# Self-attention of a decoder layer: tiles 1 to 12 in a hardware loop, and another order of the vector work inside a tile

## Chip, cores and metric

One Trainium2 chip, one of its cores. The metric is the time of one execution of the whole layer on the device, in microseconds (us).

## What is computed

A decoder layer on x of shape (4, 512, 512), float32: three residual steps, each on a layer norm of x.

```python
x = x + attn(layernorm(x))    # 16 heads of 32, rotary q and k, causal, window of 128 keys back, W_out, b_out
x = x + xattn(layernorm(x))   # 32 heads of 16 against a context, RMS-normalised q and k
x = x + moe(layernorm(x))     # 64 experts, top 8, capacity 256, SiLU-gated, inner width 192
```

In the first step a token attends to itself and at most 128 tokens before it, so a tile of 128 queries needs the keys of its own tile and of the one before it.

## The kernel before

The kernel has three phases, one after the other: self-attention, cross-attention with the routing, and the experts. Only self-attention is touched. It works on 16 tiles of 128 tokens (`NT = B * T`, four sequences of T = 4 tiles). Each engine has its own program, written out by hand; the engines meet only at semaphores that count up, and each wait is against a constant computed from the tile's number. In the kernel before, `tiles` calls `tile` 16 times in Python, so that every instruction of all 16 tiles is in the program.

Within a tile, heads are taken in four groups `g` of four. A tile's work is a pipeline over three tiles: while tile `at` has its attention done, tile `nxt` is projected to q, k and v and rotated, and `at.ahead(2)` is normalised and transposed. `last` is the tile before, whose output projection and residual are done meanwhile.

What each step is and where it runs:
- TensorE (L587 and its neighbours): `scores` of group g, `turn_prob` (transposes the scaled probabilities of the group before, L557), a projection in two parts (L95 to L97), `turn_heads` (transposes q and k of the group after, L546), and `values` of the group before (L571). `scores` waits for `qT` and `kT` of its group, that is for `take_q` and `take_k`. In group 3 there is also `turn_x` (L500), and the projection is `project_out(last)`.
- VectorE: two maxima (L446); `rotate` (L411, L414), the two products of the rotary embedding; `low_qk` (L421), the low part of q or k as the difference of two SBUF tensors, written to `stack`; `take_prob` (L430); the reciprocal of the row sums (L459); `take_k` (L426); `moments` (L388 to L391) in group 1, `normalise` (L398) in group 2, `low_x` (L403) in group 3; `low_out` and `residual`.
- ScalarE: four exponentials per group (L354), `take_prob` (L337), `take_q` (L333), `high_qk` (L323), the high part of q or k written to `stack`, after `rotate` of GpSimd and ahead of VectorE's `low_qk`; `high_x`, `high_out`, `take_v`.
- GpSimd: scales the group's probabilities with the reciprocals (L300), adds the two products of `rotate` (L287), adds the bias (L291), and computes the reciprocal deviation (L278, L280).
- SyncE: for each tile, stores the result x1, waits until it has landed, and reloads the slot with the tile four further on (L254, L258).

An engine runs its instructions strictly in the order written. VectorE's in group 2 is:

```python
maxima; rotate(nxt, 1); low_qk(nxt, 0); take_prob(at, 1); reciprocal; take_k(at, 3); normalise(at.ahead(2))
```

The expert phase (L1566) already runs most of its 64 steps in a hardware loop: five steps written out, 13 passes of four, and the rest written out, with waits against registers.

Of the kernel before, what the change touches and what calls it, by code (L numbers as in the profile page):

```python
# [16 lines left out]
B, S, D = 4, 512, 512  # L17
T = S // P
NT = B * T
# [81 lines left out]
def self_attention(nc, consts, ident, prefetch, x, w_qkv, w_out, b_out, x1, odd_sum):  # L101
# [4 lines left out]
    with ExitStack() as ctx:  # L106
# [9 lines left out]
        xs = m.sb("x", [P, T, D])  # L116
# [106 lines left out]
        class Tile:  # L223


            def __init__(self, b, t):
                self.b, self.t = b + t // T, t % T
                self.n = self.b * T + self.t

            def k(self, g):  # L230
# [4 lines left out]

            def exists(self):

                return 0 <= self.n < NT

        def tiles(engine, tile):  # L240

            for n in range(NT):
                tile(Tile(0, n))

# [4 lines left out]
        @block.sync  # L251
        def _(sp):
            def load(b, t):
                sp.dma_start(xs[:, t], x[b * T + t]).then_inc(ld_x[t], 16)  # L254

            def store(b, t):
                sp.wait_ge(s_x1b, START + b * T + t + 1)
                sp.dma_start(x1[b * T + t], xs[:, t]).then_inc(st_x[t], 16)  # L258

            sp.dma_start(odd_sum.rearrange("(n p) d -> p n d", p=P),  # L260
                         zero[:].unsqueeze(1).to_broadcast([P, NT, D])).then_inc(st_zero, 16)
            for b in range(B - 1):
                for t in range(T):
                    store(b, t)
                    sp.wait_ge(st_x[t], START + b * 16 + 16)
                    load(b + 1, t)
            for t in range(T):
                store(B - 1, t)
            for t in range(T):
                sp.wait_ge(st_x[t], START + 16 * B)  # L270
            sp.wait_ge(st_zero, 16)

        @block.gpsimd
        def _(pool):
            def deviation(at):
                n, t = at.n, at.t
                pool.wait_ge(s_mv, START + n + 1)
                pool.tensor_tensor(ve[:, t:t + 1], mv[:, t, 1:2], eps[:], ALU.add).then_inc(s_ve, 1)  # L278
                pool.wait_ge(s_ve, START + n + 1)
                pool.tensor_tensor(rstd[:, t:t + 1], ve[:, t:t + 1], half[:], ALU.pow).then_inc(s_rs, 1)  # L280

            def rotate(at, i):
                n = at.n
                pool.wait_ge(s_t, START + 4 * n + 2 * i + 2)
                if n > 0:
                    pool.wait_ge(s_lo, START + 2 * n + i - 1)
                pool.tensor_tensor(rot[:, i], t1[:, i], t2[:, i], ALU.add).then_inc(s_r, 1)  # L287

            def add_bias(at):
                pool.wait_ge(s_x1, START + at.n + 1)  # L290
                pool.tensor_tensor(xs[:, at.t], xs[:, at.t], bias[:], ALU.add).then_inc(s_x1b, 1)  # L291

            def tile(at):
                for g in range(4):
                    if g == 2 and at.ahead(2).exists():
                        deviation(at.ahead(2))
                    if g in (1, 2) and at.ahead(1).exists():
                        rotate(at.ahead(1), g - 1)
                    pool.wait_ge(s_ri, START + at.k(g) + 1)
                    pool.tensor_tensor(prob[:, 4 * g:4 * g + 4, :], prob[:, 4 * g:4 * g + 4, :],  # L300
                                       rinv[:, 4 * g:4 * g + 4].unsqueeze(2).to_broadcast([P, 4, 2 * P]),
                                       ALU.mult).then_inc(s_pn, 1)
                    if g == 3 and at.ahead(-1).exists():
                        add_bias(at.ahead(-1))

            deviation(Tile(0, 0))
            deviation(Tile(0, 1))
            rotate(Tile(0, 0), 0)
            rotate(Tile(0, 0), 1)
            tiles(pool, tile)  # L310
            add_bias(Tile(B - 1, T - 1))

        @block.scalar
        def _(act):
# [30 lines left out]
            def tile(at):  # L345
                last, nxt = at.ahead(-1), at.ahead(1)
                for g in range(4):
                    if g == 1 and last.exists():
                        high_out(last)
                    for p in range(2):  # L350
                        act.wait_ge(s_mx, START + 2 * at.k(g) + p + 1)
                        for i in range(2):
                            h = 4 * g + 2 * p + i
                            act.activation(prob[:, h, :], sc_ps[p][:, i, :], ACT.Exp, bias=nmax[:, h:h + 1],  # L354
                                           accum_out=rsum[:, h:h + 1]).then_inc(s_ex[p], 1)
                    if g > 0:
                        take_prob(at, g - 1)
                    elif last.exists():
                        take_prob(last, 3)
                    if g == 3 and at.ahead(2).exists():  # L360
                        high_x(at.ahead(2))
                    if g < 3:
                        take_q(at, g + 1)
                    if g in (1, 2) and nxt.exists():
                        high_qk(nxt, g - 1)
                    if g == 3 and nxt.exists():
                        take_q(nxt, 0)
                        take_v(nxt)

# [11 lines left out]
        def _(dve):  # L381
# [58 lines left out]
            def tile(at):  # L440
                last, nxt = at.ahead(-1), at.ahead(1)
                for g in range(4):
                    for p in range(2):
                        dve.wait_ge(s_sc[p], START + at.k(g) + 1)
                        h = 4 * g + 2 * p
                        dve.tensor_reduce(nmax[:, h:h + 2], sc_ps[p][:], AX.X, ALU.max, negate=True).then_inc(s_mx, 1)  # L446
                    if g in (1, 2) and nxt.exists():
                        rotate(nxt, g - 1)
                    if g == 1 and last.exists():
                        low_out(last)  # L450
                    if g in (2, 3) and nxt.exists():
                        low_qk(nxt, g - 2)
                    if g > 0:
                        take_prob(at, g - 1)
                    elif last.exists():
                        take_prob(last, 3)
                    for i in range(2):
                        dve.wait_ge(s_ex[i], START + 2 * at.k(g) + 2)
                    dve.reciprocal(rinv[:, 4 * g:4 * g + 4], rsum[:, 4 * g:4 * g + 4]).then_inc(s_ri, 1)  # L459
                    if g < 3:  # L460
                        take_k(at, g + 1)
                    elif nxt.exists():
                        take_k(nxt, 0)
                    if g == 1 and at.ahead(2).exists():
                        moments(at.ahead(2))
                    if g == 2 and at.ahead(2).exists():
                        normalise(at.ahead(2))
                    if g == 3 and at.ahead(2).exists():
                        low_x(at.ahead(2))
                    if g == 3 and last.exists():  # L470
                        residual(last)

# [19 lines left out]
        def _(pe):  # L492
# [27 lines left out]
            def project_out(at, part=range(C)):  # L520
                n = at.n
                if part[0] == 0:
                    pe.wait_ge(s_oh, START + n + 1)
                    pe.wait_ge(s_ol, START + n + 1)
                    k_read = 4 * (n + 3)
                    if n + 2 >= NT:
                        k_read = 4 * NT
                        pe.wait_ge(s_x1, START + n)
                    pe.wait_ge(s_t, START + k_read)
                last = product(pe, pr_ps[1][:], lambda c: oTh[:, c], lambda c: oTl[:, c], lambda c: oh[:, c],  # L530
                               lambda c: ol[:, c], C, part)
                if part[-1] == C - 1:
                    last.then_inc(s_op, 1)

            def turn_heads(at, g):
                n, k = at.n, at.k(g)
                for i in range(2):
                    if g == 0:
                        pe.wait_ge(s_hi, START + 2 * n + i + 1)
                        pe.wait_ge(s_lo, START + 2 * n + i + 1)  # L540
                    if k > 0:
                        pe.wait_ge((s_qe, s_ke)[i], START + k)
                        if k > 1:
                            pe.wait_ge(s_pe[i], START + k - 1)
                    for j in range(4):
                        done = pe.transpose(tn_ps[i][0:3 * D1, j, :], stack[:, at.t % 2, i, 4 * g + j, :].bitcast(F32),  # L546
# [3 lines left out]
            def turn_prob(at, g):  # L550
                k = at.k(g)
                pe.wait_ge(s_pn, START + k + 1)
                heads_read = min(k + 2, 4 * NT)
                for i in range(2):
                    pe.wait_ge((s_qe, s_ke)[i], START + heads_read)
                    for j in range(4):
# [18 lines left out]
            def scores(at, g):  # L575
# [2 lines left out]
                pe.wait_ge(s_qe, START + k + 1)  # L578
                pe.wait_ge(s_ke, START + k + 1)
                for p in range(2):  # L580
                    if k > 0:
                        pe.wait_ge(s_ex[p], START + 2 * k)
                    pe.matmul(sc_ps[p][:], identb[:], mask[:, kind].unsqueeze(1).to_broadcast([P, 2, 2 * P]), start=True,
                              stop=False)
# [1293 lines left out]
```

## Time and profile before

| | |
|---|---|
| Time, median of 3 runs | 1621.8 us (1621.71 to 1624.14) |
| Time of the profiled execution | 1621.8 us, span in the profile 1620.0 us |
| Busy of the span: TensorE, VectorE, ScalarE, GpSimd | 1403.3, 1026.3, 972.0, 759.5 us |
| Granted TensorE clock, mean of the span | 0.944 of full speed |
| Chain that ended last: TensorE's share | 30% |

The span runs from the first to the last instruction. A busy time counts instructions that do work; waits, branches and register instructions are not in it. Self-attention lasts until about 450 us of the span.

### The profile page before, as it was taken

What the parts mean: (1) busy time and instruction counts of PE and PEld (TensorE: products, weight loads), DVE (VectorE), ACT (ScalarE), POOL (GpSimd) and SP (SyncE); (2) the same over time, 40 slices, a digit from 0 to 9 for tenths busy, and PEclk for the clock granted to TensorE, in tenths of its full rate; (3) what the DMA queues carried; (4) which work ended last, traced back from release to release, by engine and by line L of the source; (5) the groups of instructions that cost most, each with busy time, mean ns of one, the idle gap of its engine ahead of it and who ended that gap; (6) DMA issues with size and microseconds to landing.
All of it is one profiled execution on the core that took longest, in us unless ns stands there. A gap on an engine that the chain in (4) does not pass through costs nothing. (4 is left out here: it accounts for less than half of the span.)

```text
span 1620.0 us, 27999 instructions
## 1 busy us (share of the span) xinstructions
PE 1403.3 (87%) x9603; PEld 1035.6 (64%) x9603; DVE 1026.3 (63%) x2044; ACT 972.0 (60%) x1969; POOL 759.5 (47%) x492
## 2 busy tenths in 40 slices
PE   3999999999867578988998878749999999999990
PEld 2777877777645334444444423238999999999980
DVE  4677676776535324343434568747888888888870
ACT  3666565665523346744754766527777777777760
POOL 2445454454400126334533600024777777777762
PEclk9999999999979889989999998859999999999995
DMA  9000000000022783680690491267999999999977
GB/s 335 2 20 21 27 14 28 15 27 21 8 94 69 125 135 69 109 187 29 110 203 27 95 139 44 65 195 207 297 297 298 296 299 298 297 294 290 303 154 129
DMA packets 133108, 229.78 MB, mean 142 GB/s; under 512 B 17865, under 2 KB 51145, under 8 KB 132496
## 3 DMA queue, kind: packets, MB, share of 16 engines
q1 hardware_dynamic: 103184, 154.98, 35.5%
q0 software_dynamic: 29248, 72.53, 20.0%
q8 instruction: 58, 0.95, 0.2%
q10 hardware_dynamic: 576, 0.98, 0.2%
q14 instruction: 42, 0.34, 0.1%
HBM read 163.78 MB, written 71.83 MB: 145 GB/s over the span
## 5 line engine op out<-in xcount | busy, mean ns | idle before, releaser
L1035 ACT ACTIVATE shared<-xa_ring 128x1024 f32<-128x1024 f32 x256 | 247.0, 1031 | 94.8 <-PE xa_ring L1435 94.6
L997 POOL TENSOR_TENSOR shared<-shared,xa_half 128x32 f32<-128x32 f32 x24 | 130.3, 5428 | 251.7 <-DVE shared L1158 251.7
L1602 POOL DMA_INDIRECT ex_xg<-xn,token x128 | 173.9, 1359 | 81.1 <-issue 61.5
L354 ACT ACTIVATE sa_prob<-sa_sc_ps,sa_nmax 128x256 f32<-128x256 f32 x256 | 117.8, 472 | 93.5 <-DVE sa_nmax L446 93.5
L300 POOL TENSOR_TENSOR sa_prob<-sa_prob,sa_rinv 128x1024 f32<-128x1024 f32 x64 | 121.1, 1893 | 95.6 <-DVE sa_rinv L459 95.6
L95 PE MATMUL ex_ba<-ex_xh,ex_wh 128*128 128x256 f32 x512 | 150.7, 294 | 3.7 <-DVE ex_xl L1716 3.7
L97 PE MATMUL ex_ba<-ex_xh,ex_wl 128*128 128x256 f32 x512 | 145.9, 285 | 0.0
L96 PE MATMUL ex_ba<-ex_xl,ex_wh 128*128 128x256 f32 x512 | 145.8, 285 | 0.0
L1447 PE MATMUL xa_out<-shared 128*17 128x512 f32 x1024 | 140.3, 621 | 0.5 <-ACT shared L1035 0.4
L1703 DVE TENSOR_TENSOR ex_wl<-shared,ex_wh 128x1024 fp32r<-128x1024 f32 (+1 forms) x128 | 116.9, 955 | 36.3 <-ACT ex_wh L1646 36.3
L1435 PE MATMUL xa_ring<-xa_qT,xa_kT 48*128 48x512 f32 x512 | 103.8, 473 | 12.8 <-ACT shared L1035 8.2
L1613 POOL DMA_INDIRECT out_dram<-ex_y,target x64 | 103.0, 1609 | 23.1 <-issue 23.1
L1613 POOL DMA_INDIRECT odd_sum<-ex_y,target x64 | 102.8, 1606 | 22.5 <-issue 19.2
L95 PEld LDWEIGHTS ex_ba<-ex_xh,ex_wh 128*128 128x128 f32 x512 | 98.6, 193 | 19.5 <-issue 19.5
L1646 ACT ACTIVATE ex_wh<-shared 128x1024 fp32r<-128x1024 f32 (+1 forms) x128 | 100.2, 831 | 17.1 <-PEq L1553 17.1
L446 DVE TENSOR_REDUCE sa_nmax<-sa_sc_ps 128x2 f32<-128x512 f32 x128 | 82.5, 686 | 27.1 <-PE sa_sc_ps L587 27.1
L96 PEld LDWEIGHTS ex_ba<-ex_xl,ex_wh 128*128 128x128 f32 x512 | 99.1, 193 | 0.0
L97 PEld LDWEIGHTS ex_ba<-ex_xh,ex_wl 128*128 128x128 f32 x512 | 98.9, 193 | 0.0
L287 POOL TENSOR_TENSOR sa_rot<-sa_t 128x512 f32<-128x512 f32 x32 | 47.0, 1467 | 97.5 <-DVE sa_t L414 97.5
L426 DVE CAST sa_kT<-sa_tn_ps 96x512 fp32r<-96x512 f32 x64 | 44.0, 687 | 73.8 <-PE sa_tn_ps L546 73.8
L1661 ACT ACTIVATE ex_sg<-ex_ba 128x256 f32<-128x256 f32 x64 | 24.5, 383 | 107.5 <-PE ex_bb L97 107.5
L1716 DVE TENSOR_TENSOR ex_xl<-ex_bx,ex_xh 128x512 fp32r<-128x512 f32 x128 | 82.5, 686 | 8.1 <-ACT ex_xh L1657 6.1
(223 smaller groups left out, 3929.6 us busy)
## 6 DMA issues: line engine op xcount, KB each, us to landing
shared<-in_L_ffn_gate_proj_dram SPq DMA_DIRECT2D x64, 384.0 KB, 5.8
shared<-in_L_ffn_up_proj_dram SPq DMA_DIRECT2D x64, 384.0 KB, 7.7
turned<-stage SPq DMA_DIRECT2D x64, 256.0 KB, 2.8
shared<-in_L_ffn_down_proj_dram SPq DMA_DIRECT2D x64, 256.0 KB, 5.1
xa_kT<-turned SPq DMA_DIRECT2D x96, 128.0 KB, 8.9
xa_qT<-turned SPq DMA_DIRECT2D x96, 128.0 KB, 11.5
shared<-in_L_ffn_down_proj_dram SPq DMA_DIRECT2D x64, 128.0 KB, 6.6
sa_x<-in_x_dram SPq DMA_DIRECT2D x16, 256.0 KB, 2.7
```

The lines of the kernel that those rows point to most:

```text
L95: pe.matmul(out, hi_l(c), hi_r(c), start=(c == 0), stop=False)
L96: pe.matmul(out, hi_l(c), lo_r(c), start=False, stop=False)
L97: last = pe.matmul(out, lo_l(c), hi_r(c), start=False, stop=(stop and c == chunks - 1))
L300: pool.tensor_tensor(prob[:, 4 * g:4 * g + 4, :], prob[:, 4 * g:4 * g + 4, :], rinv[:, 4 * g:4 * g + 4].unsqueeze(2).to_broadcast([P, 4, 2 ...
L354: act.activation(prob[:, h, :], sc_ps[p][:, i, :], ACT.Exp, bias=nmax[:, h:h + 1], accum_out=rsum[:, h:h + 1]).then_inc(s_ex[p], 1)
L997: pool.tensor_tensor(power[:, i], ms[:, i], half[:], ALU.pow).then_inc(s_pw, 1)
L1035: act.activation(prob[:, w % 2, 2 * i:2 * i + 2, :], ring[i][:], ACT.Exp, scale=D2 ** -0.5).then_inc(s_ex[i], 1)
L1435: last = pe.matmul(ring[u][:, i, :], kT[half, pair, kt * P:(kt + 1) * P], qT[half, pair, :], start=True, stop=True)
L1447: last = pe.matmul(out_ps[32 * i:32 * i + D2 + 1, :], v[:, b % 2, kt, 4 * g + i, :], prob[:, w % 2, i, :], start=(kt == 0), stop=(kt == T ...
L1602: pool.indirect_dma_start(out=xg[:, e % RING, j, :], out_offset=None, in_=xn3, in_offset=bass.IndirectOffsetOnAxis(token[:, at:at + 1], 0))\
L1613: pool.indirect_dma_start(out=odd_sum if e % 2 else out, out_offset=bass.IndirectOffsetOnAxis(target[:, at:at + 1], 0), in_=y[:, e % RING, ...
L1703: dve.tensor_tensor(lo, src, hi.bitcast(F32), ALU.subtract).then_inc(s_wl, 1)
```

## The change

`tiles` now calls tile 0, a hardware loop of three passes with four tiles each (tiles 1 to 12), and tiles 13 to 15. In the loop the tile's number is an expression of the loop's register, and with it every semaphore threshold of the four compute engines and SyncE, and the addresses of x and x1. Functions that asked for the number's value take a register as "exists". Beside this, steps change places within a tile: on GpSimd `rotate` comes after the scaling of its group; on ScalarE `high_qk(nxt, 0)` moves from the end of group 1 to group 2, ahead of `take_q`, and `high_qk(nxt, 1)` from the end of group 2 to the start of group 3; on VectorE `take_prob` comes ahead of `rotate`, `low_qk(nxt, 0)` goes behind the reciprocal of group 2, and `take_k` goes behind `moments`, `normalise` and `low_x`.

```diff
             def __init__(self, b, t):
-                self.b, self.t = b + t // T, t % T
+                self.b, self.t = (b + t // T if t // T else b), t % T
...
-                return 0 <= self.n < NT
+                return not isinstance(self.n, int) or 0 <= self.n < NT
 
         def tiles(engine, tile):
 
-            for n in range(NT):
-                tile(Tile(0, n))
+            tile(Tile(0, 0))
+            with engine.Fori(0, B - 1) as b:
+                for i in range(1, T + 1):
+                    tile(Tile(b, i))
+            for i in range(1, T):
+                tile(Tile(B - 1, i))
...
             def load(b, t):
-                sp.dma_start(xs[:, t], x[b * T + t]).then_inc(ld_x[t], 16)
+                sp.dma_start(xs[:, t], x[bass.ds(b * T + t, 1), :, :].rearrange("a p d -> (a p) d")).then_inc(ld_x[t], 16)
...
-            for b in range(B - 1):
+            with sp.Fori(0, B - 1) as b:
...
# GpSimd, tile
                     if g == 2 and at.ahead(2).exists():
                         deviation(at.ahead(2))
-                    if g in (1, 2) and at.ahead(1).exists():
-                        rotate(at.ahead(1), g - 1)
                     pool.wait_ge(s_ri, START + at.k(g) + 1)
...
                                        ALU.mult).then_inc(s_pn, 1)
+                    if g in (1, 2) and at.ahead(1).exists():
+                        rotate(at.ahead(1), g - 1)
# ScalarE, tile
                     if g == 1 and last.exists():
                         high_out(last)
+                    if g == 3 and nxt.exists():
+                        high_qk(nxt, 1)
...
                         take_prob(last, 3)
+                    if g == 2 and nxt.exists():
+                        high_qk(nxt, 0)
                     if g == 3 and at.ahead(2).exists():
                         high_x(at.ahead(2))
                     if g < 3:
                         take_q(at, g + 1)
-                    if g in (1, 2) and nxt.exists():
-                        high_qk(nxt, g - 1)
-                    if g == 3 and nxt.exists():
+                    elif nxt.exists():
                         take_q(nxt, 0)
                         take_v(nxt)
# VectorE, tile
-                    if g in (1, 2) and nxt.exists():
-                        rotate(nxt, g - 1)
                     if g == 1 and last.exists():
                         low_out(last)
-                    if g in (2, 3) and nxt.exists():
-                        low_qk(nxt, g - 2)
                     if g > 0:
                         take_prob(at, g - 1)
                     elif last.exists():
                         take_prob(last, 3)
+                    if g in (1, 2) and nxt.exists():
+                        rotate(nxt, g - 1)
+                    if g == 3 and nxt.exists():
+                        low_qk(nxt, 1)
                     for i in range(2):
                         dve.wait_ge(s_ex[i], START + 2 * at.k(g) + 2)
                     dve.reciprocal(rinv[:, 4 * g:4 * g + 4], rsum[:, 4 * g:4 * g + 4]).then_inc(s_ri, 1)
-                    if g < 3:
-                        take_k(at, g + 1)
-                    elif nxt.exists():
-                        take_k(nxt, 0)
+                    if g == 2 and nxt.exists():
+                        low_qk(nxt, 0)
                     if g == 1 and at.ahead(2).exists():
                         moments(at.ahead(2))
                     if g == 2 and at.ahead(2).exists():
                         normalise(at.ahead(2))
                     if g == 3 and at.ahead(2).exists():
                         low_x(at.ahead(2))
+                    if g < 3:
+                        take_k(at, g + 1)
+                    elif nxt.exists():
+                        take_k(nxt, 0)
```

The rest of the diff lets the tests `n > 0`, `k > 0`, `k > 1`, `n + 2 >= NT` and `min(k + 2, 4 * NT)` of TensorE's and GpSimd's waits pass with a register; in the loop the general branch of each is taken. `store` has its address written as `load` has.

## Rows read from the trace of the kernel before

**Rows 1.** Stretches of one steady tile: busy us and instructions of each engine, clock.
```profile
core 0: us, PE busy (x) PEld busy (x) DVE busy (x) ACT busy (x) POOL busy (x), PEclk, DMA share, GB/s
200.18:206.48 6.30, 6.30 (x54) 4.86 (x51) 4.92 (x9) 4.55 (x12) 3.07 (x2) 1.00 0.01 3
206.48:212.79 6.31, 6.31 (x54) 4.87 (x51) 5.31 (x12) 3.96 (x11) 3.92 (x5) 1.00 0.00 0
...
sum 25.40, PE 25.40 PEld 20.06 DVE 18.22 ACT 15.51 POOL 12.47; mean PE 6.35 PEld 5.01 DVE 4.56 ACT 3.88 POOL 3.12
```

**Rows 2.** Timeline, TensorE: start, us, engine, line, operation, out<-in.
```profile
207.42 1.04 PE L557 MATMUL sa_tn_ps<-ident,sa_prob 128*128 128x128 f32 x8
...
212.79 0.39 PE L583 MATMUL sa_sc_ps<-sa_mask,sa_identb 128*128 128x512 bf16 x1
```

**Rows 3.** Timeline, VectorE, group 2 of that tile.
```profile
209.55 0.68 DVE L421 TENSOR_TENSOR sa_stack<-sa_rot,sa_stack 128x512 fp32r<-128x512 f32 x1
...
210.75 0.17 DVE L459 RECIPROCAL sa_rinv<-sa_rsum 128x4 f32<-128x4 f32 x1
211.63 0.69 DVE L426 CAST sa_kT<-sa_tn_ps 96x512 fp32r<-96x512 f32 x1 [0.71 <-PE sa_tn_ps L546]
212.23 1.26 DVE L398 TENSOR_SCALAR sa_xn<-sa_x,sa_mv,sa_rstd 128x512 f32<-128x512 f32 x1
```

**Rows 4.** Timeline, ScalarE, groups 2 and 3.
```profile
209.68 0.61 ACT L337 ACTIVATE sa_pT<-sa_tn_ps 128x512 f32<-128x512 f32 x1
...
211.58 1.05 ACT L323 ACTIVATE sa_stack<-sa_rot 128x1024 fp32r<-128x1024 f32 x1
214.17 0.47 ACT L354 ACTIVATE sa_prob<-sa_sc_ps,sa_nmax 128x256 f32<-128x256 f32 x1 [1.55 <-DVE sa_nmax L446]
```

**Rows 5.** Timeline, GpSimd, group 2.
```profile
209.71 1.65 POOL L287 TENSOR_TENSOR sa_rot<-sa_t 128x512 f32<-128x512 f32 x1 [1.92 <-DVE sa_t L414]
211.32 1.89 POOL L300 TENSOR_TENSOR sa_prob<-sa_prob,sa_rinv 128x1024 f32<-128x1024 f32 x1
```

**Rows 6.** Timeline, VectorE and GpSimd, group 1.
```profile
204.44 0.17 DVE L459 RECIPROCAL sa_rinv<-sa_rsum 128x4 f32<-128x4 f32 x1
204.69 1.89 POOL L300 TENSOR_TENSOR sa_prob<-sa_prob,sa_rinv 128x1024 f32<-128x1024 f32 x1
...
205.93 0.68 DVE L388 BATCH_NORM_STATS2 sa_st<-sa_x 128x6 f32<-128x512 f32 x1
...
206.72 0.17 DVE L391 BATCH_NORM_AGGREGATE sa_mv<-sa_st 128x2 f32<-128x6 f32 x1
```

**Rows 7.** Timeline, before the first tile: GpSimd and VectorE at once.
```profile
38.68 1.52 POOL L287 TENSOR_TENSOR sa_rot<-sa_t 128x512 f32<-128x512 f32 x1 [1.58 <-DVE sa_t L414]
38.97 1.78 DVE L421 TENSOR_TENSOR sa_stack<-sa_rot,sa_stack 128x512 fp32r<-128x512 f32 x1
```

**Rows 8.** Timeline, cross-attention: GpSimd and VectorE at once.
```profile
705.28 5.43 POOL L997 TENSOR_TENSOR shared<-shared,xa_half 128x32 f32<-128x32 f32 x1 [11.78 <-DVE shared L1158]
...
707.17 0.42 DVE L1209 TENSOR_TENSOR stage<-stage,xa_scaled 128x256 f32<-128x256 f32 x1
```

**Rows 9.** Chain that ended last, expert phase: TensorE's transposes, first and last of 62.
```profile
1104.84 0.87 PE ex_bx L1762 x8
...
1566.40 0.87 PE ex_bx L1762 x8
```

**Rows 10.** Timeline, ScalarE in the expert phase: a written-out and a looped step.
```profile
1112.44 0.38 ACT L1661 ACTIVATE ex_sg<-ex_ba 128x256 f32<-128x256 f32 x1 [1.58 <-PE ex_bb L97]
...
1399.97 0.38 ACT L1661 ACTIVATE ex_sg<-ex_ba 128x256 f32<-128x256 f32 x1 [1.59 <-PE ex_bb L97]
```

**Rows 11.** Timeline, SyncE's queue: a store and the load behind it.
```profile
221.47 0.32 SPq L258 DMA_DIRECT2D x<-sa_x  x1
223.49 0.33 SPq L254 DMA_DIRECT2D sa_x<-in_x_dram  x1
```

**Rows 12.** The one-column copy of `moments`: shortest, median and longest ns.
```profile
L390 DVE COPY sa_gate<-sa_st x16: 152/154/156, 24.5 to 384.6; 128x1 f32<-128x1 f32 x16
```

More of the change, by code:

```diff
@@ L253, in load @@
             def load(b, t):
-                sp.dma_start(xs[:, t], x[b * T + t]).then_inc(ld_x[t], 16)
+                sp.dma_start(xs[:, t], x[bass.ds(b * T + t, 1), :, :].rearrange("a p d -> (a p) d")).then_inc(ld_x[t], 16)
             def store(b, t):
                 sp.wait_ge(s_x1b, START + b * T + t + 1)
-                sp.dma_start(x1[b * T + t], xs[:, t]).then_inc(st_x[t], 16)
+                sp.dma_start(x1[bass.ds(b * T + t, 1), :, :].rearrange("a p d -> (a p) d"), xs[:, t]).then_inc(st_x[t], 16)
             sp.dma_start(odd_sum.rearrange("(n p) d -> p n d", p=P),
                          zero[:].unsqueeze(1).to_broadcast([P, NT, D])).then_inc(st_zero, 16)
-            for b in range(B - 1):
+            with sp.Fori(0, B - 1) as b:
                 for t in range(T):
@@ L284, in rotate @@
                 pool.wait_ge(s_t, START + 4 * n + 2 * i + 2)
-                if n > 0:
+                if not isinstance(n, int) or n > 0:
                     pool.wait_ge(s_lo, START + 2 * n + i - 1)
@@ L525, in project_out @@
                     k_read = 4 * (n + 3)
-                    if n + 2 >= NT:
+                    if isinstance(n, int) and n + 2 >= NT:
                         k_read = 4 * NT
@@ L540, in turn_heads @@
                         pe.wait_ge(s_lo, START + 2 * n + i + 1)
-                    if k > 0:
+                    if not isinstance(k, int) or k > 0:
                         pe.wait_ge((s_qe, s_ke)[i], START + k)
-                        if k > 1:
+                        if not isinstance(k, int) or k > 1:
                             pe.wait_ge(s_pe[i], START + k - 1)
@@ L552, in turn_prob @@
                 pe.wait_ge(s_pn, START + k + 1)
-                heads_read = min(k + 2, 4 * NT)
+                heads_read = k + 2
+                if isinstance(k, int):
+                    heads_read = min(heads_read, 4 * NT)
                 for i in range(2):
@@ L580, in scores @@
                 for p in range(2):
-                    if k > 0:
+                    if not isinstance(k, int) or k > 0:
                         pe.wait_ge(s_ex[p], START + 2 * k)
```

## The prediction

> **What bounds the kernel now.** I read the page first (its busy shares), then the stretches of one tile of self-attention, the only phase that the diff touches, and then each engine's timeline in that tile. The phase runs 16 tiles of 128 tokens, and a tile is four groups of four heads. [rows 1]: the four groups of a steady tile take 25.40 us and TensorE is busy in all of it, at a granted clock of 1.00; the other engines are busy 18.22, 15.51 and 12.47 us. TensorE is the bound and has no gap, so nothing done earlier by another engine shortens a steady tile. A step made later lengthens it by whatever exceeds its slack. What counts is what each TensorE step waits for, and how long before it that is ready. The clock stays at the same level in this phase, so no step is repriced by it.
>
> I take the tile whose group 1 starts at 200.18, and write times on its clock. Group 2 starts at 206.48, group 3 at 212.79 [rows 1, 2]. `scores` of group 3 waits for ScalarE's `take_q` and VectorE's `take_k` of that group. Now `take_k` ends at 211.63 + 0.69 = 212.32 [rows 3], 0.47 us ahead of the scores. That slack is the thin place.
>
> **The change: the order.** In group 2 VectorE did two maxima, `rotate`, `low_qk(nxt, 0)`, `take_prob`, reciprocal, `take_k`, `normalise`. The new order is two maxima, `take_prob`, `rotate`, reciprocal, `low_qk(nxt, 0)`, `normalise`, `take_k`. So `take_k` now stands behind two instructions, and the first of them waits for ScalarE's `high_qk(nxt, 0)`, which is itself moved from an earlier group's end to this group, behind `take_prob`. Step by step, with hand-offs of 0.08 us (VectorE's reciprocal of group 1 ends at 204.61, GpSimd starts at 204.69 [rows 6]) and VectorE instructions 0.60 us apart [rows 3]:
> - `take_prob` needs TensorE's transposes, which end at 207.42 + 1.04 = 208.46 [rows 2], so it starts at 208.54; the two `rotate` products at 209.14 and 209.74, the reciprocal at 210.34 to 210.51. That is 0.41 earlier than the 210.75 of now [rows 3], and worth nothing, as the scaled probabilities are next needed at 213.73 or later.
> - GpSimd scales `prob` at once (it no longer does its `rotate` first): 210.59 to 212.48, at 1.89 us [rows 5]. Its `rotate` then follows.
> - ScalarE: `take_prob` from 209.68 for 0.61 as now, then `high_qk(nxt, 0)`, 1.05 us [rows 4]: about 210.20 to 211.25. Its input is there by then: GpSimd's `rotate(nxt, 0)` starts when its scaling ends, 204.69 + 1.89 = 206.58, and takes 1.65 at most [rows 5, 6].
> - VectorE's `low_qk(nxt, 0)` may start at 211.33. But it reads two SBUF operands while GpSimd is inside its scaling. [rows 7] has the case: a `low_qk` started at 38.97 beside a GpSimd add that ended at 40.20, took 1.78 us instead of 0.68, and ended at 40.75, 0.55 after GpSimd's. I take the same here: 212.48 + 0.55 = 213.03.
> - GpSimd's `rotate` was waiting. Beside a `low_qk` that ended at 210.23 it ended at 211.36, 1.13 later [rows 3, 5]. Here: 213.03 + 1.13 = 214.16.
> - `normalise` meets that `rotate`. Now it starts at 212.23 beside a scaling that ends at 211.32 + 1.89 = 213.21 and ends itself at 213.49, 0.28 later [rows 3, 5]. Here: 214.16 + 0.28 = 214.44.
> - `take_k`, 0.69, starting 0.04 before that end as its successor does now: to 215.09, and the scores of group 3 at 215.17 in place of 212.79. TensorE stands still for 2.38 us.
>
> The Trainium skill, SBUF — State Buffer, § SBUF: two separate sides, says that VectorE, with two SBUF inputs or in a two-port mode, and GpSimd take a shared port pair as an exclusive lock for a whole instruction. By that rule low_qk, rotate and normalise follow one another as in the sum above; [rows 7] agrees with 1.78 us, while [rows 8] has a two-input subtraction or product of 0.42 us inside a GpSimd power of 5.43 us and was not held up.
>
> After this stall each later step stands as before relative to TensorE. Group 3: `high_qk(nxt, 1)` before the exponentials can run 214.2 to 215.3, while the exponentials start at 214.17 + 2.38 = 216.55 [rows 4], so it is hidden; were the stall gone, it would push them by about 1 us. `low_qk(nxt, 1)` finds GpSimd idle. `low_x` before `take_k(nxt, 0)` costs nothing, since that `take_k` waits for TensorE's transposes anyway. Group 1: `moments` goes ahead of `take_k`. It lasts 206.72 + 0.17 - 205.93 = 0.96 us; from the reciprocal's end at 204.61 that gives 205.57, `take_k` to 206.26, its hand-off 206.34: 0.14 before the scores of group 2 [rows 1, 6]. Hidden, but thin. GpSimd's `rotate` behind the scaling is needed only in the next group by ScalarE. All other moves: nothing.
>
> How often: `normalise(at.ahead(2))` and `low_qk(nxt, 0)` both exist in tiles 0 to 13, so 14 x 2.38 = 33.3 us. In tile 14 only `low_qk` is left: 213.03, `take_k` to 213.68, scores at 213.76, +0.97. Tile 15 has neither. Sum: 34.3 us.
>
> **The change: the loop.** Tiles 1 to 12 become three passes of a hardware loop of four tiles; semaphore waits compare with a register, x and x1 are addressed by one, and there are two jumps back. The expert phase already does all that. Its transposes come every 7.57 us from 1104.84 to 1566.40, (1566.40 - 1104.84) / 61 = 7.566, over unrolled steps, 13 passes and the rest [rows 9], with 11 waits of TensorE in each step; a group here has 12 to 14 in 6.3 us. ScalarE's gap before its Silu is 1.58 us unrolled and 1.59 in the loop [rows 10]. So I cost loop and register waits at 0; what hides them is that each sequencer is ahead of its engine. From the other side: this body is longer than theirs (816 matmuls and as many weight loads against 216), and if a jump back had to fetch code I price it by the nearest round trip to memory, store issue to the following load's issue, 223.49 - 221.47 = 2.02 us [rows 11], twice: 4.0 us. SyncE's loads stay hidden: the reload issued at 223.49 is read at the earliest at 230.0 by the moved `moments`, and the tile gets longer.
>
> **Sum.** The profiled execution took 1621.8 us, as the median does (span 1620.0 and 1.8 around it). 1621.8 + 34.3 = 1656.1 us.
>
> **Rivals.**
> - *VectorE keeps the port for `normalise`.* What no row shows is who is served when both engines queue. Then `normalise` follows `low_qk` directly: 213.03 + 0.28 = 213.31, `take_k` 213.96, scores 214.04, +1.25 x 14 + 0.97 = 18.5: 1640.3 us. For it: VectorE's request can be the earlier one. Against: GpSimd's `rotate` was waiting when `low_qk` began. If instead GpSimd takes the port for both its instructions first, the end is 0.1 us later per tile, the same case as the forecast.
> - *`low_qk` isn't held up*, as in [rows 8]. It ends at 212.01, `normalise` at 212.48 + 0.28 = 212.76, `take_k` 213.41, scores 213.49: +0.70 x 14 = 9.8 us: 1631.6.
> - *The one-column copy in `moments` is held too.* It now falls inside GpSimd's scaling of group 1 (204.69 to 206.58). Its 16 runs took 0.15 us each, none beside such an instruction [rows 12]. If held, it ends at 206.73, `take_k` near 207.55, scores at 207.63, +1.15 x 14 = 16.1 on top: 1672.2. Against: one element needs no second port.
> - *The jumps fetch code*, 4 us on top if TensorE is hit: 1660.1; other engines hit at other times could add some us more. The Trainium skill, Advanced Engine Details and Errata, § ISA Cache, gives the instruction cache only two lines, so that a long body would be fetched again; no run here shows such a gap.
> - *Faster*: the weight loads stand idle 25.40 - 20.06 = 5.34 us in each tile [rows 1]. Were that a lack of instructions, and fed the short loop better, it would have to give TensorE back more than 34.3 / 12 = 2.86 us in each of the 12 looped tiles; at 3.4 us the kernel takes 1656.1 - 40.8 = 1615.3. Against: TensorE's matmuls leave no gap for it.
> - *The order isn't felt*, because `take_k` is in time: needs VectorE's two instructions and `high_qk` to fit in 0.47 us. Even without any port, 211.33 + 0.60 + 0.28 + 0.65 is past 212.79.
>
> **How the numbers follow.** Forecast case 0.57, code fetch on top 0.08 (both near 1656 to 1660), VectorE keeps the port 0.14, `low_qk` not held 0.08, copy held 0.07, no change 0.03, faster 0.03. Range: 1631 takes in the two smaller cases; 1666 the forecast with fetches on several engines and 0.4 us per tile of error in hand-offs. Outside lie the held copy and the last two, 0.13, and some of each edge. A change of 0.2%, 3.2 us, is about what a measurement of this kernel can tell from none. Slower 0.94, same 0.03, faster 0.03.
>
> **What would show it.** In the changed profile: TensorE idle some 2.4 us before `scores` of group 3 in 14 tiles, released by VectorE's `sa_kT`; `low_qk` of group 2 near 1.7 us long and half of the 32 only; `normalise` stretched behind GpSimd's `rotate`; a steady tile of 27.8 us; the phases behind it unchanged and 34 us later. No gap on TensorE at group 2's scores, nor at the loop's ends. I am wrong if that gap is near 1.3 or 0.7 us (the port), if a second gap stands before group 2 (the copy), or if gaps come every four tiles (the loop).

## The result, and the profile after

The changed kernel takes 1673.8 us (median of 4 runs, 1669.6 to 1677.0) where the kernel before takes 1621.8: ratio 1.0327, 95% interval 1.0301 to 1.0355, so about 53 us slower. The forecast was 1656.1 us, range 1631 to 1666. The direction and the main mechanism were right, the size was not: the time lies outside the range.

The profiled execution has a span of 1678.1 us against 1620.0. GpSimd's last instruction of self-attention, the bias of the last tile, starts at 513.5 us instead of 455.4. That is 58.1 us later, which is the whole difference of these two spans. The page of the changed kernel:

```profile
span 1678.1 us, 28691 instructions
...
PE 1419.7 (85%) x9603; PEld 1053.1 (63%) x9603; DVE 1050.1 (63%) x2044; ACT 972.8 (58%) x1969; POOL 759.6 (45%) x492
...
PEclk9989999999997989998998998877999999999995
```

The timeline of group 2 in one looped tile answers to [rows 2, 3, 5]. TensorE's end of group 2 and start of group 3:

```profile
213.26 0.64 PE L581 MATMUL sa_out_ps<-sa_pT,sa_v 128*32 128x128 f32 x16
216.37 0.39 PE L593 MATMUL sa_sc_ps<-sa_mask,sa_identb 128*128 128x512 bf16 x1 [2.46 <-DVE sa_kT L432]
```

VectorE in the same stretch:

```profile
211.45 0.17 DVE L465 RECIPROCAL sa_rinv<-sa_rsum 128x4 f32<-128x4 f32 x1
212.42 1.71 DVE L427 TENSOR_TENSOR sa_stack<-sa_rot,sa_stack 128x512 fp32r<-128x512 f32 x1 [0.81 <-ACT sa_stack L327]
214.06 1.48 DVE L404 TENSOR_SCALAR sa_xn<-sa_x,sa_mv,sa_rstd 128x512 f32<-128x512 f32 x1
215.46 0.68 DVE L432 CAST sa_kT<-sa_tn_ps 96x512 fp32r<-96x512 f32 x1
```

GpSimd in the same stretch:

```profile
211.69 1.90 POOL L302 TENSOR_TENSOR sa_prob<-sa_prob,sa_rinv 128x1024 f32<-128x1024 f32 x1 [1.85 <-DVE sa_rinv L465]
...
213.54 1.71 POOL L291 TENSOR_TENSOR sa_rot<-sa_t 128x512 f32<-128x512 f32 x1
```

The reader sees the forecast chain, step for step. `low_qk` takes 1.71 us and ends at 214.13, 0.54 after GpSimd's scaling. `normalise` takes 1.48 us and ends at 215.54, 0.29 after GpSimd's `rotate`. `take_k` follows, and TensorE has stood still for 2.46 us (forecast 2.38). A tile whose groups hold nothing but this gap takes 27.75 us (371.59 to 399.34), forecast 27.8. Who waited for whom on TensorE, 70 to 480 us (in us: total, times, longest):

```profile
PE sa_sc_ps L593 <- DVE sa_kT L432: 30.0, 13, 2.5
PE sa_sc_ps L593 <- issue: 10.0, 4, 3.4
```

The first line is that gap. The second holds what I had not forecast: four gaps in which TensorE waited for nothing that the profile shows. Two of them, 3.38 and 3.37 us, stand where the loop jumps back; the other two are the last tiles' key waits under another name (2.34 and 0.93). TensorE's timeline, two starts of scores:

```profile
122.40 0.60 PE L593 MATMUL sa_sc_ps<-sa_mask,sa_identb 128*128 128x512 bf16 x1 [2.45 <-DVE sa_kT L432]
...
193.84 0.61 PE L593 MATMUL sa_sc_ps<-sa_mask,sa_identb 128*128 128x512 bf16 x1 [3.38 <-issue]
```

Both matmuls last 0.60 us instead of the 0.39 of [rows 2]. After the first of these two gaps the granted clock (the last column but two, as in [rows 1]) is 0.50 for 6 us, the lower of its two levels (1.2 and 2.4 GHz), while TensorE is busy throughout:

```profile
122.40:128.40 6.00, 6.00 (x23) 5.34 (x24) 3.45 (x6) 3.02 (x10) 0.89 (x1) 0.50 0.01 4
```

In stretches of 100 us the clock of this phase was 1.00 before, as in this one:

```profile
170.00:270.00 100.00, 100.00 (x805) 78.89 (x805) 71.26 (x130) 62.01 (x180) 49.24 (x36) 1.00 0.07 22
```

After the change it was:

```profile
70.00:170.00 100.00, 92.23 (x693) 74.10 (x682) 64.79 (x109) 52.13 (x154) 39.51 (x29) 0.91 0.05 17
170.00:270.00 100.00, 89.22 (x678) 71.72 (x677) 65.97 (x114) 52.03 (x152) 42.36 (x32) 0.95 0.05 17
270.00:370.00 100.00, 86.77 (x664) 69.69 (x663) 65.94 (x108) 50.54 (x148) 41.08 (x30) 0.95 0.05 17
```

So the 58.1 us of these two executions divide into 14 key gaps (12 in the loop of about 2.46 us, two outside it of 2.33 and 2.34) and one of 0.93, together 35.1; two gaps at the jumps (6.8); minus 1.4 because group 1 now takes 6.21 in place of 6.30 us; and about 18 us in which TensorE worked at the lower clock. The last term is the remainder. Measured by itself, by the lengths of the ten groups behind gaps (for example 9.50 us where 6.59 is usual), it comes to 18 us too. The profiled execution is one of the longer ones, with a span of 1678.1 us where those of the four behind the median are 1667.8 to 1675.2, and a granted clock over the span of 0.934 where theirs is 0.938 to 0.942; so in most executions this term is presumably smaller.

### The profile page after: what moved, and what is told of

Same layout as the page of the kernel before. It is cut to its first block and busy times, and to the rows that moved or that the text cites. A ratio compares the mean times of both kernels' runs of the same rounds, so it can differ in the third digit from the quotient of the medians.

```text
span 1678.1 us, 28691 instructions
## 1 busy us (share of the span) xinstructions
PE 1419.7 (85%) x9603; PEld 1053.1 (63%) x9603; DVE 1050.1 (63%) x2044; ACT 972.8 (58%) x1969; POOL 759.6 (45%) x492
## 5 line engine op out<-in xcount | busy, mean ns | idle before, releaser
L593 PE MATMUL sa_sc_ps<-sa_mask,sa_identb 128*128 128x512 bf16 x128 | 53.1, 415 | 43.9 <-DVE sa_kT L432 30.9
L95 PE MATMUL sa_pr_ps<-sa_wh,sa_xh 128*128 128x512 f32 x192 | 84.5, 440 | 1.5 <-DVE sa_xl L409 1.5
## 6 DMA issues: line engine op xcount, KB each, us to landing
xa_qT<-turned SPq DMA_DIRECT2D x96, 128.0 KB, 10.5
```

The source lines that it names most:

```text
L95: pe.matmul(out, hi_l(c), hi_r(c), start=(c == 0), stop=False)
```

## The experiments

**The order alone, written out.**

```diff
-            tile(Tile(0, 0))
-            with engine.Fori(0, B - 1) as b:
-                for i in range(1, T + 1):
-                    tile(Tile(b, i))
-            for i in range(1, T):
-                tile(Tile(B - 1, i))
+            for n in range(NT):
+                tile(Tile(0, n))
```

> The new order of steps, with all 16 tiles written out on the four compute engines (SyncE keeps its loop). Theory A (two separate costs, order and loop, each made larger by the granted clock): TensorE idles 2.46 us before the scores of group 3 in 14 tiles, 34.4 us in sum, the 3.4 us gaps every four tiles are gone, and some stretches after a gap run at the lower clock: 1656 to 1665 us. Rival (the lower clock comes from the loop, not from the gaps): clock 1.00 after all gaps, 1656 to 1657 us. Rival (nearly all is the order's): 1670 us or more.

Measured: 1657.7 us against 1617.8 on the same chip, ratio 1.0256 (1.0229 to 1.0282), 40 us; self-attention ends 40.0 us later than in the profile before. The gaps of the jumps are gone, and those before the scores of group 3 are 2.32 to 2.34 us, 0.12 less than in the loop. TensorE's waits, 70 to 440 us:

```profile
PE sa_sc_ps L589 <- issue: 30.6, 14, 2.3
```

These are 13 key gaps and a smaller one; "issue" is wrong here as a cause, since each gap ends 0.1 us after `take_k` does. With tile 0's gap and the 0.94 of tile 14 the gaps make 33.7 us. After five of the gaps the group 3 that follows lasts 8.0 to 8.2 us in place of 6.6, together 7.7 us. Those are stretches at the lower clock: 33.7 and 7.7, less the 1.4 of group 1, are the 40.0. So theory A holds: the order costs its gaps and then some more by the clock. The time alone would fit the first rival as well; it is the lower clock without any loop that rules it out.

**The loop alone.** The kernel as changed, with the order of steps in `tile` of the kernel before on all three engines, as in this edit on GpSimd:

```diff
+                    if g in (1, 2) and at.ahead(1).exists():
+                        rotate(at.ahead(1), g - 1)
                     pool.wait_ge(s_ri, START + at.k(g) + 1)
...
-                    if g in (1, 2) and at.ahead(1).exists():
-                        rotate(at.ahead(1), g - 1)
```

> The hardware loop on all engines with the order of the kernel before. Theory A: no gap before the scores of group 3, two gaps of about 3.4 us where the loop jumps back, with 4 to 5 us of lower clock behind each: 1629 to 1638 us. Rival (the loop's gap arises only where VectorE's late keys have kept TensorE's sequencer from running ahead): no such gap here, 1622 us.

Measured: 1635.0 us, ratio 1.0120 (1.0089 to 1.0150), 17 us. Self-attention ends 10.5 us later than in the profile before; where the other 7 us are is not shown. From tile 1 on no tile but those at the jumps is longer than before; there the profile has, of TensorE from 70 to 420 us:

```profile
PE sa_sc_ps L589 <- issue: 6.8, 2, 3.6
```

The groups behind these two gaps are 1.3 and 2.7 us longer than usual, at the lower clock. The rival, that the gap needs late keys, fell. Order and loop alone add to 57 us, about what both cost together.

**The keys first.** The changed kernel with one call moved back:

```diff
+                    if g == 2:
+                        take_k(at, g + 1)
                     if g == 2 and nxt.exists():
                         low_qk(nxt, 0)
...
-                    if g < 3:
+                    if g < 2:
                         take_k(at, g + 1)
-                    elif nxt.exists():
+                    elif g == 3 and nxt.exists():
                         take_k(nxt, 0)
```

> The changed kernel with one call moved back: in group 2 VectorE runs take_k of group 3 ahead of low_qk and normalise, as it did before. Theory A (the 2.4 us is the keys standing behind the two port-bound steps, nothing else in the new order costs): the gap before the scores of group 3 falls to 0 to 0.5 us, what is left is the loop's, 1629 to 1640 us. Rival (other moved steps, as high_qk ahead of the exponentials or take_q behind high_qk, are late next): gaps of 0.5 to 1 us per tile remain on other steps, 1640 to 1650 us.

Measured: 1631.4 us, ratio 1.0087 (1.0061 to 1.0113). One call gives back some 40 us, part of it because the gaps at the jumps have gone as well; 14 us are left. The key gap is gone. What is next late is `take_prob` on ScalarE, behind exponentials that `high_qk(nxt, 1)` now holds up; TensorE's waits from 70 to 420 us:

```profile
PE sa_tn_ps L556 <- ACT sa_pT L341: 4.2, 13, 0.4
```

That is the step I had said would be exposed once the stall is gone. A tile takes 25.83 us against 25.40. But this kernel has no gap of the jumps' kind (the groups there last 7.33 us where 7.18 is usual), though TensorE's program is the same as in the loop-only kernel. That surprise led to the experiments on the jump, further down.

**Half of the scaling.** The order written out, and GpSimd scales two heads instead of four in group 2; the probabilities of the other two stay unscaled, so the output is wrong:

```diff
+                    w = 2 if g == 2 else 4
-                    pool.tensor_tensor(prob[:, 4 * g:4 * g + 4, :], prob[:, 4 * g:4 * g + 4, :],
-                                       rinv[:, 4 * g:4 * g + 4].unsqueeze(2).to_broadcast([P, 4, 2 * P]),
+                    pool.tensor_tensor(prob[:, 4 * g:4 * g + w, :], prob[:, 4 * g:4 * g + w, :],
+                                       rinv[:, 4 * g:4 * g + w].unsqueeze(2).to_broadcast([P, w, 2 * P]),
                                        ALU.mult).then_inc(s_pn, 1)
```

> The new order written out, with GpSimd scaling only two of the four heads of group 2 (the other two heads' probabilities stay unscaled), so that its instruction there is about half as long. Nothing on TensorE waits for the end of this scaling at that time. Port theory (low_qk and normalise wait for GpSimd's running instruction, one after the other): the scaling ends 0.95 us earlier, low_qk takes 0.7 to 0.9 us in place of 1.7, and TensorE's gap falls from 2.46 to about 1.5 us, 14 x 0.95 = 13 us less than with the whole scaling. Rival (VectorE is late only by its own instructions and by ScalarE): low_qk stays near 1.7 us and the gap at 2.4 us.

Measured: 1639.9 us, ratio 1.0150 (1.0116 to 1.0183). VectorE's and GpSimd's timelines in one tile:

```profile
114.02 0.86 DVE L424 TENSOR_TENSOR sa_stack<-sa_rot,sa_stack 128x512 fp32r<-128x512 f32 x1 [0.81 <-ACT sa_stack L324]
114.80 1.49 DVE L401 TENSOR_SCALAR sa_xn<-sa_x,sa_mv,sa_rstd 128x512 f32<-128x512 f32 x1
```

```profile
113.29 1.04 POOL L299 TENSOR_TENSOR sa_prob<-sa_prob,sa_rinv 128x512 f32<-128x512 f32 x1 [1.86 <-DVE sa_rinv L462]
114.29 1.72 POOL L287 TENSOR_TENSOR sa_rot<-sa_t 128x512 f32<-128x512 f32 x1
```

The scaling is 0.85 us shorter, `low_qk` takes 0.86 in place of 1.71, and TensorE's gap is 1.49 in place of 2.34 (each against the order alone). All three move by the same 0.85 us, so VectorE waits for the end of GpSimd's instruction, and the rival falls. The rows also show who is served when both queue: VectorE's `low_qk`, then GpSimd's `rotate`, then VectorE's `normalise`. The time fell by 18 us where 14 x 0.85 is 12. The rest is the clock: with gaps of 1.49 us it stayed at 1.00 in all three stretches from 70 to 370 us, as in this one, where the whole scaling gave 0.95, 0.98 and 0.98:

```profile
170.00:270.00 100.00, 95.01 (x768) 75.90 (x768) 70.11 (x124) 57.82 (x169) 41.80 (x32) 1.00 0.07 22
```

**Which engine's jump.** Of the four compute engines TensorE alone runs the loop, then all but TensorE, both with the order of the kernel before and with SyncE in its loop; the edit in `tiles` (the other kernel has `==`):

```diff
+            if engine.engine != mybir.EngineType.PE:
+                for n in range(NT):
+                    tile(Tile(0, n))
+                return
```

> Order of the kernel before; only TensorE (and SyncE) run the loop, the other three engines have all tiles written out. Theory F (TensorE waits for its own instructions where it jumps back): the two gaps of 3.2 to 3.7 us of the looped kernel stay. Rival (another engine's jump, or all jumps at once, is what TensorE waits for): the gaps are gone.

> Order of the kernel before; TensorE has all tiles written out, VectorE, ScalarE, GpSimd and SyncE run the loop. Theory F: no gap of TensorE over 0.5 us between 70 and 420 us. Rival (another engine's jump is late): gaps of 1 to 4 us at the two places, released by that engine.

With TensorE alone in the loop both gaps stay, 7.1 us in sum, longest 3.7, and self-attention ends at 466.0, as in the loop-only kernel (465.9). With all others in the loop TensorE waits for nobody from 70 to 420 us, and the phase ends at 455.2. So the loop costs on TensorE only. In single runs the two took 1630.7 and 1617.3 us against 1611.7 for the kernel before, and 5.6 us are no more than single runs of one kernel differ by. The second was timed again:

> Order of the kernel before, all engines but TensorE looped, timed. Theory (all of the loop's cost sits on TensorE's jumps and on what the clock does after them): no difference, ratio 0.998 to 1.002. Rival (register waits of the other engines cost too): 2 to 6 us slower, ratio 1.001 to 1.004.

Measured: 1618.6 against 1618.4 us, ratio 1.0001 (0.9982 to 1.0019), 12 and 17 runs. Looping four engines costs nothing that can be measured, their register waits included.

**Length of the body.** The kernel before, its expert loop (4 steps per pass) with 16, 12 and 8 steps per pass:

```diff
-            with eng.Fori(1, ROUNDS) as r:
-                for k in range(1, RING + 1):
-                    step(RING * r + k, k % RING, r + k // RING)
+            LONG = 4
+            with eng.Fori(0, 3) as q:
+                for j in range(LONG):
+                    r = LONG * q + j + 1
+                    for k in range(1, RING + 1):
+                        step(RING * r + k, k % RING, r + k // RING)
...
```

> The kernel before, with the expert phase's loop of 13 passes of 4 steps made into 3 passes of 16 steps, a body about as long on TensorE as that of the self-attention loop (864 matmuls against 816). Theory F with body length (a short body stays at hand, a long one is brought anew at each jump): TensorE gets a gap of 1 to 4 us at the two jumps back, near steps 21 and 37, where the loop of 4 steps has none. Rival (length doesn't matter, the place or the waits do): the steps keep coming every 7.57 us.

> The kernel before with an expert loop of 4 passes of 12 steps: 648 matmuls and as many weight loads in TensorE's body, about 5.5 instruction packets of 256. Theory F with body length: the body stays at hand, no gap at the three jumps and few instruction packets in the loop. Rival (every body above four steps is fetched anew): gaps of about 3 us at the jumps, and packets all along.

> The kernel before with an expert loop of 6 passes of 8 steps: 432 matmuls and as many weight loads in the body. Both readings of body length expect what the loop of 4 steps has, no gap, unless a body of any length over one packet's worth is fetched anew, then gaps of about 3 us at five jumps.

With 16 steps TensorE's transposes, 7.57 us apart elsewhere, come 10.64 and 12.61 us apart at the first jump (10.34 and 11.04 at the second). Each jump has two gaps in which TensorE waited for nothing that the profile shows, 2.93 and 3.42 us at the first, 2.62 and 3.32 at the second. The chain that ended last, at the first (start, us):

```profile
1251.08 0.87 PE ex_bx L1765 x8
...
1254.24 2.93 issue
...
1261.72 0.87 PE ex_bx L1765 x8
...
1264.88 3.42 issue
...
1274.33 0.87 PE ex_bx L1765 x8
```

With 12 and 8 steps they come every 7.57 us over all jumps (one step of 7.72 in the latter). These were single runs, 1639.0 us for 16 steps against 1611.7, 1618.3 and 1623.9 for 12 and 8 against a median of 1618.4. The instruction queue shows why (1140 to 1500 us; packets, MB, share of the engines), 16 steps first, then 12:

```profile
q8 instruction: 24, 0.39, 0.4%
```

```profile
q8 instruction: 5, 0.08, 0.1%
```

A packet is 16 KB, 0.39 MB / 24. The long body is fetched from memory in every pass, the shorter one once. The same queue in self-attention, 75 to 400 us: the kernel before (written out) 22 packets, the changed kernel 23, loop only 26, TensorE alone 26, but the keys-first kernel only 8. With all engines but TensorE in the loop it has 22 as well, so these packets are TensorE's. The keys-first kernel:

```profile
q8 instruction: 8, 0.13, 0.2%
```

In the keys-first kernel seven packets come between 70 and 160 us, in the loop's first pass, and none until about 380, past its end (the 8 are six of these and two behind the loop). In the others they come all along. Written out, this costs TensorE no gap; it is the jump back that does, and at each jump three packets come within about 6 us (near 188, 190 and 194 us in the changed kernel, around its gap of 3.38 us).

**What keeps the body at hand.** Keys first once more, and the loop-only kernel with GpSimd's scaling ahead of its `rotate`, as in the changed kernel.

> The kernel with take_k of group 3 ahead of low_qk once more, to see whether its jumps back are free again. TensorE's program is the same as in the loop-only kernel, which had gaps of 3.2 and 3.6 us there. If the gap depends on the execution, this one has it now in one or both jumps (about 3 us each); if it depends on the timing of this kernel, it is 0.2 us or less again.

> The loop-only kernel with one step of the new order: GpSimd scales the group's probabilities ahead of its rotate. TensorE's program is unchanged. GpSimd's sum for k then comes 1 to 2 us later, ScalarE's high_qk(nxt, 1) with it, the exponentials of group 3 by about 0.5 us, and TensorE waits about 0.35 us for take_prob in group 3, as in the kernel with the keys first. Reading 1 (a small regular wait of TensorE in group 3 is what kept its loop body at hand there): no gap at the jumps, few instruction packets between 160 and 380 us, 1625 to 1632 us. Reading 2 (it was another of the moved steps): the two gaps of 3.2 to 3.7 us stay and the small waits come on top, 1634 to 1642 us.

Keys first again had 8 packets and no gap, in a single run of 1634.1 us. The scaling-first kernel took 1636.7 us, ratio 1.0112 (1.0080 to 1.0144), above the 1625 to 1632 expected without gaps; it had 7 packets and no gap at the jumps, but TensorE waits longer than I expected, and in group 2:

```profile
PE sa_tn_ps L550 <- ACT sa_pT L341: 10.4, 13, 0.8
```

Two bodies with some regular wait stayed at hand; those of loop only and TensorE only, without such waits, did not, and neither did that of the changed kernel with its wait of 2.46 us. TensorE's program is the same in all of them. So a body of 816 matmuls and as many loads can go either way, and what differs between these kernels is the other engines' programs. Whether they act by their timing or, say, by where the code comes to lie in memory, no run separates; the cause stays open.

## Why the prediction was wrong

- **The order of the vector work: right.** 14 gaps of 2.38 us were forecast; 2.32 to 2.34 came written out and 2.45 to 2.48 in the loop. Tile 14 was forecast at 0.97 and had 0.93. The order alone costs 40 us where 34.3 were forecast: its gaps add to 33.7, 1.4 come off for group 1, and 7.7 are the clock's. The half scaling shows that VectorE waits behind GpSimd's running instruction, and its rows show the alternation that the forecast took; the rival in which VectorE keeps the port for `normalise` fell, and so did the one in which `low_qk` isn't held up. The Trainium skill, SBUF — State Buffer, § SBUF: two separate sides, has the shared port pair as an exclusive lock for the whole instruction; these traces agree, 0.85 us for 0.85 us.
- **"The clock stays at the same level in this phase, so no step is repriced by it": the step that failed.** This term was set to nothing and measured about 18 us in the profiled execution, half as much as the gaps themselves. I read the granted clock of a phase without gaps and carried it over to one with 15 of them. Written out, gaps of 2.3 us were followed by stretches at the lower clock in 5 of 14 tiles; in the changed kernel behind eight of the 14 key gaps and both jumps; with gaps of 1.5 us behind none of 14. Each of these counts is from one execution.
- **"So I cost loop and register waits at 0": the second step that failed, for TensorE.** Register waits and the jumps of the other engines cost nothing. TensorE's jump cost 3.4 us twice, and its own share of the clock: the loop alone is 17 us slower in time, 10.5 of it shown inside self-attention. The order alone, 40 us on top of 1621.8, would have stayed within the range. The rival of fetched code had the mechanism and a bound of 4.0 us for both jumps; the gaps were 6.8. The expert loop was the wrong witness, with a body a quarter as long; I named the difference and gave it a chance of 0.08.
- **Hidden moves: right.** `moments` ahead of `take_k` opened no gap before group 2, the one-column copy still takes 0.15 us, now inside GpSimd's scaling (at 206.47, the scaling from 205.93 for 1.90), and `high_qk(nxt, 1)` was felt only once the big gap was gone.
- **How much code stays at hand: more than the rival's rule allows.** A loop whose first pass took seven packets ran on without another in the keys-first kernel. The Trainium skill, Advanced Engine Details and Errata, § ISA Cache, gives 256 instructions to 16 KB, 128 KB for TensorE, and two lines. The packets agree with 16 KB. By 256 instructions to a packet, 12 expert steps, 1296 matmuls and loads, are over five packets (an estimate from that page's figure); they stayed at hand, and that is more than two lines of that size.

The forecast of 1656.1 us, the clock's 18 and the jumps' 6.8 make 1681, near the 1679.9 of the profiled execution (its span and the 1.8 us around it). This is no test, since the clock's term is read from that same execution. The median of 1673.8 leaves 17.7 us beside the forecast, so an estimate for it is 6.8 us for the jumps and about 11 for the clock.

## What to carry to other kernels

When one engine has no gaps, the smallest slack ahead of each of its waits is what an edit can spend. Here one cast put behind two port-bound instructions cost 40 us of the 53. Moving it back in front gave some 40, the gaps at the jumps among them, and laid bare a smaller wait of 0.3 us in each tile. A gap on TensorE should be priced twice, once for its length and once for the stretch at the lower clock that can follow. A rolled loop is free only while its body stays at hand: count the instructions of the longest program, look at the instruction queue's packets in the trace, and take as witness only a loop of like length.

## What the runs showed of the hardware

- Instruction fetch is visible: 22 packets of 16 KB per 325 us of written-out TensorE code, none while a loop body stays at hand. Bodies of 648 matmuls and as many loads stayed, 864 did not, and 816 did or did not, with the same TensorE program beside different programs of the other engines. A jump to a body that had gone left TensorE idle for 3.2 to 3.7 us in self-attention (six jumps in three kernels), and twice, for 2.6 to 3.4 us each, at each jump of the expert loop of 16 steps.
- In the loop, where TensorE's waits are against a register, `scores` start 0.23 us after `take_k` ends (216.14 to 216.37); written out, against a constant, 0.10 (290.37 to 290.47 in the kernel with the order alone). Hence gaps of 2.46 and 2.34 us for the same chain.
- The wait views put the same wait down to "issue" in one kernel and to VectorE's keys in another. The order of ends shows which it was.
